# Slots by source padded to pairs of tiles instead of quads, in a four-layer graph network

### Which function is being tuned?

```python
edge_index = jnp.stack([src, dst])
x = x + L0(relu(layernorm(x)), ...)      # sums by dst
x = x + L1(relu(layernorm(x)), ...)      # sums by dst
x = x + L2(relu(layernorm(x)), ...)      # sums by dst
# the last layer sums by src
h = relu(layernorm(x))
i, j = edge_index[0], edge_index[1]      # i = src, j = dst
msg = h[j] + (edge_attr_16 @ We + be)
agg = jax.ops.segment_sum(msg, i, num_segments=12500)
y = (1.0 + eps) * h + agg
y = relu(y @ W1 + b1) @ W2 + b2
x = x + layernorm(y) * gamma + beta
```

### What was edited?

The padding unit of the slots by source becomes two tiles in place of four. By the formula for QUADS there are 1,664 units and 416 groups where there were 880 and 440. A group of eight tiles then holds four sums in place of two; all four stand in one PSUM bank (four slices of 81 words, 128 words apart), where each of the two had a bank of its own. VectorE makes four adds a group, and a turn of eight groups has 32 places to load into registers in place of 16. The first stage counts 1,664 units, and the padding tile `padq` is half as wide. In `scatter_messages` the two turned one-hot buffers move to another place in SBUF, as the table of places is longer.

```diff
-QT = 4
+QT = 2
 RING2 = 8
 OWN = 2
 LENT = 2
@@ scatter_messages
     goal = [b.take(G, I32) for _ in range(RS)]
-    hot_t = [b.take(G * LANES // 2, BF16) for _ in range(2)]
+    over = Buffers(spare, RS * G * TERM)
+    hot_t = [over.take(G * LANES // 2, BF16) for _ in range(2)]
@@ source_sums
     GQ = G // QT
 
-    ps = [[psum[:, 512 * (GQ * q + u):512 * (GQ * q + u) + MW] for u in range(GQ)] for q in range(RING)]
+    ps = [[psum[:, 512 * q + P * u:512 * q + P * u + MW] for u in range(GQ)] for q in range(RING)]
```

### What did one profiled run look like?

How to read it: one execution, slowest core, us unless ns; L and a number is a source line. 1 busy time by engine, 2 the same in 40 slices (tenths; PEclk the granted TensorE clock), 3 DMA queues, 4 the chain that set the end, 5 groups by cost and what they waited for, 6 DMA issues and landing times. The chain is left out here.

```text
span 28454.7 us, 259974 instructions
## 1 busy us (share of the span) xinstructions
PE 14662.3 (52%) x74513; PEld 12301.9 (43%) x74514; DVE 10374.9 (36%) x14927; ACT 2481.5 (9%) x6161; POOL 15724.4 (55%) x16724
## 2 busy tenths in 40 slices
PE   3555554455555555555555565555555533333336
PEld 1333332355555555555555545555555422222236
DVE  7666666322222222222222232222222333333346
ACT  2000000000000000000000010000000021211237
POOL 3666666555555554555555525555555466666667
PEclk6555555555555555555555565555555566666668
DMA  2222222111111111111111121111111122222237
GB/s 98 79 80 79 79 77 62 49 43 45 43 45 45 43 45 41 43 44 44 44 43 45 43 95 45 43 45 45 43 45 43 43 69 70 69 70 69 69 119 244
DMA packets 977824, 1768.43 MB, mean 62 GB/s; under 512 B 330709, under 2 KB 439157, under 8 KB 977221
## 3 DMA queue, kind: packets, MB, share of 16 engines
q1 hardware_dynamic: 467604, 1113.69, 12.1%
q0 software_dynamic: 506528, 652.41, 9.5%
q10 hardware_dynamic: 3600, 1.13, 0.0%
HBM read 1263.51 MB, written 502.56 MB: 62 GB/s over the span
## 5 line engine op out<-in xcount | busy, mean ns | idle before, releaser
L1211 PE MATMUL psum<-arena 128*128 128x64 f32 x38112 | 8522.3, 404 | 6882.4 <-issue 6777.1
L1211 PEld LDWEIGHTS psum<-arena 128*128 128x128 f32 x38112 | 8650.7, 328 | 7456.2 <-issue 7381.7
L1115 POOL DMA_INDIRECT arena<-table,arena x6352 | 6018.9, 948 | 5546.7 <-DMA arena<-rec 3431.3
L1157 DVE TENSOR_TENSOR arena<-arena,psum 128x1024 f32 x1191 | 1454.9, 1222 | 12367.9 <-remote 10569.6
L1115 POOL DMA_INDIRECT arena<-ptable,arena x3176 | 3014.7, 949 | 2764.3 <-DMA arena<-rec 1786.0
L706 POOL DMA_INDIRECT rec<-arena x3125 | 2991.9, 957 | 2183.5 <-issue 1833.6
L1276 POOL DMA_INDIRECT rec<-arena x3176 | 3043.4, 958 | 1993.1 <-issue 997.3
L1138 DVE TENSOR_TENSOR arena<-psum,arena 128x2048 f32<-128x2048 f32 x1191 | 2719.3, 2284 | 0.0
L483 PE MATMUL psum<-arena 128*128 128x196 bf16 (+1 forms) x4375 | 1379.1, 429 | 2150.8 <-DVE arena L614 1238.1
L1364 PE MATMUL psum<-arena 128*128 x6352 | 1011.7, 321 | 2670.4 <-ACT arena L1336 1734.6
L1364 PEld LDWEIGHTS psum<-arena 128*128 128x128 bf16 x6352 | 739.0, 116 | 2912.5 <-issue 2753.4
(11 more groups left out here) (216 smaller groups left out, 10180.2 us busy)
## 6 DMA issues: line engine op xcount, KB each, us to landing
arena<-rec SPq DMA_DIRECT2D x297, 1408.0 KB
arena<-rec SPq DMA_DIRECT2D x440, 488.0 KB
arena<-in_edge SPq DMA_DIRECT2D x625, 232.0 KB
arena<-rec SPq DMA_DIRECT2D x400, 352.0 KB
arena<-table,arena POOLq DMA_INDIRECT x6352
rec<-arena POOLq DMA_INDIRECT x6301
table<-arena SPq DMA_DIRECT2D x196, 512.0 KB
arena<-ptable,arena POOLq DMA_INDIRECT x3176
```

Of the source, the lines that this page charges most:

```text
L1115: nc.gpsimd.indirect_dma_start(rows[q][:, j * D:(j + 1) * D], None, tab, bass.IndirectOffsetOnAxis(ap=idx[:, j, field:field + 1], axis=0)) ...
L1157: v.tensor_tensor(sums, sums, ps[q % 2], ALU.add).then_inc(s_add, 1)
L1211: last = nc.tensor.matmul(ps[q % 2][:, bass.ds(ats[j] + h * D, D)], hot[q % HB][:, at:at + P], rows[q][:, j * D:(j + 1) * D], start=False, ...
```

### How long did it take before?

| what | value |
|---|---|
| median of 3 runs | 28451.17 us (28450.12 to 28460.19) |
| profiled execution: time, span | 28456.47 us, 28454.7 us |
| mean granted TensorE clock | 0.542 |
| busy, whole span | PE 14662.3, DVE 10374.9, ACT 2481.5, POOL 15724.4 us |
| 27700 to 27900 us: busy | PE 140.89, DVE 130.17, ACT 156.91, POOL 166.40 us |
| 27700 to 27900 us: DMA | 0.83 of 16 engines, 287 GB/s |
| 28100 to 28300 us: DMA | 0.82 of 16 engines, 287 GB/s |
| adds of line 1418 | 880, from 27584.2 to 28344.1 us |

### What did the forecast say?

VectorE, with almost no slack, was taken to bound the sums by source: a turn of 14.07 + 5.8 + 3.4 - 0.3 = 23.0 us, 52 making 1196 us against 774, 422 us longer; plus 3 us, 28,876 us, range 28,690 to 28,940.

### Faster or slower?

New time over old: 1.0158, so slower.

The changed kernel took 28895.85 us (median of 8 runs, 28883.28 to 28904.65), the kernel before in the same session 28447.14 us (8 runs, 28413.74 to 28494.81). The ratio is 1.0158, 95% interval 1.0147 to 1.0169: slower by 449 us. The profiled execution took 28880.26 us, its span is 28878.1 us.

What follows compares the result with a forecast made beforehand.

Steps and rivals of the forecast that it cites:

- The load goes by register: Sums by source: loading 32 places a turn, not 16, at 0.21 us a register, adds 3.4 us a turn.
- The two adds: Sums by source, VectorE: two more chained adds a group, 0.36 us apart, cost 0.72 us a group, 5.8 us a turn.
- Little slack: Sums by source: VectorE has almost no slack in its turn; it absorbs perhaps 0.3 us of the added work.
- The turn before: Sums by source before the change: 14.07 us a turn of eight groups, 774 us for the stage.
- The dropped groups: Sums by source: 24 of 440 groups, three turns of 14.07 us, fall away and save 42 us.
- The first stage: Extra quad counting in the first stage costs a few us at most, counted as 3 us.
- The strongest way to be not slower: Reads from HBM hide VectorE's added work, turns stay 14.07 us: 28,409 us; faster 1%, within 0.2% 2%.

### Why was the prediction right?

The prediction said 28,876 us; the kernel took 28,895.85 us. Its mechanism was right, and some of its terms were off by a little.

**The cause.** The change dropped 24 of 440 groups, but it doubled two pieces of VectorE's work that depend on the number of sums: the adds, from two to four a group, and the places loaded into registers, from 16 to 32 a turn of eight groups. VectorE set the pace of this stage already, so both landed on the time almost in full. The stage of the sums by source went from 759.9 to 1201.8 us. In the changed kernel, with the load halved alone it took 1026.2 us, with the adds halved alone 906.5 us, and with both halved 719.1 us.

**The load goes by register: right.** The prediction divided the idle 3.4 us before each turn's first add by the 16 registers of the load, got 0.21 us each, and put 32 at 3.4 us more. Measured were 6.93 us before the first add with 32 registers and 3.39 us with 16 in otherwise the same kernel. The load itself, by the view of its line, takes 7.14 and 3.62 us: 223 and 226 ns a register. So the prediction's 3.4 us more a turn was 3.55 us. The Trainium skill's "Runtime: NRT & Kernel Launch", section "Instruction fetch mechanics", gives about 200 ns a register, for loads from HBM; this load reads SBUF, and 223 ns is near that figure, 12% above it.

**The two adds: right in kind, a little small.** The prediction took the spacing of two chained adds, 0.36 us in the one pair it read, and not their busy time of 0.24 us, and counted 5.8 us a turn. Over the whole stage of the changed kernel the spacing is 0.38 us in the mean, so 16 more adds take 6.1 us of VectorE's turn. On the time, halving the adds alone gave back 5.68 us a turn; putting them back where only 16 places are loaded cost 5.91 us. By busy time the forecast would have been 16 x 0.24 = 3.8 us a turn and some 100 us too little over 52 turns.

**Little slack: right, but the size was a guess.** The prediction let slack (time of VectorE's turn that new work can fill) absorb 0.3 us a turn, with no row behind the figure. From one turn's first add to the next one's, the turn went from 13.92 us to 23.28 us (means over the stage by the traces, first and last turns left out): 9.36 us more, where the two costs make 6.1 + 3.55 = 9.65 us. So 0.3 us a turn was indeed absorbed. Hardly any of it was VectorE waiting, as its adds waited 3.2 us for TensorE in the whole stage before. VectorE's one-hots became shorter instead, from 268 to 256 ns each, which for 32 a turn is an estimated 0.4 us. That the 0.3 us came out is luck.

**The turn before: a little large.** The prediction took 14.07 us for it and 55 x 14.07 = 774 us for the stage, although the adds that it read ran for 759.9 us; 13.92 us is the measured turn. The stage after was forecast at 52 x 23.0 = 1196 us and measured at 1201.8 us. These two differences, 14 and 6 us, are the 20 us by which the forecast of 422 us for the stage fell short of the measured 441.9 us.

**The dropped groups: right.** They were put at 42 us. With the load and the adds both halved, which takes both costs away again, the stage was 40.8 us shorter than before the change, and the kernel took 0.9983 of the time before (0.9974 to 0.9993).

**The first stage: too small to see.** Three microseconds were put down for counting more units. The first scattering of records begins at 315.7 us in the changed kernel's trace and at 318.0 us in that of before, so nothing was added up to there.

**The strongest way to be not slower** was that the reads from HBM set the pace and hide VectorE's new work. It had something for it, as ScalarE waited 178 us for reads. The kernel before with only its load doubled, its other work unchanged, was slower by a ratio of 1.0061 (1.0038 to 1.0084), some 176 us, where this way allowed none to speak of. The reads were late because their buffers were freed late: they fell from 288 to 170 GB/s with the change, while ScalarE's waiting for them grew from 114 us in 650 us to 518 us in 1050 us, and they were back at 288 GB/s with the load and the adds both halved. The queue that issues the reads waited for TensorE to free a buffer in both kernels, 1.2 us a read before the change and 2.4 us after it.

**Not the PSUM bank.** The kernel before with its two sums in one bank took 1.0001 of its time (0.9991 to 1.0010). Four sums in one bank were in the run with both costs halved, which was faster than the kernel before.

**Left open.** The medians differ by 449 us and the two profiled executions by 423.4 us; outside the stage the profiled changed kernel is 18.5 us quicker. Both are within the spread of the runs, and no run tells whether a part of them belongs to the change. Halving the adds alone shortened the stage by 295.3 us, 22 us less than was expected; 15.7 us of waiting for TensorE and an estimated 5 us of longer one-hots explain nearly all of it. Why one-hots take 256 ns in the mean in one kernel and 268 ns in the other is not shown.

### What carries over to other kernels?

Before padding is cut by a finer unit, count what is paid per unit: here 5.5% fewer groups were worth 41 us, and twice as many sums a group cost 483 us. Price dependent instructions by the distance of their starts, taken over many of them, and not by their busy time. Where an engine that sets the pace is idle by "issue" at a regular interval, find the code line that runs there and read the view of that line: a register load in a loop is not counted as busy, but stands there with its length. When several engines wait for each other in a ring, the one to speed up is the one whose idle time no other engine ends; a DMA that is "waited for" while its rate falls is a victim.

### What did the runs show of the hardware?

A register load on VectorE has hardly any fixed part: 3.62 us for 16 registers and 7.14 us for 32. VectorE starts none of its later instructions in that time, and idled 6.93 us a turn in the changed kernel. The rest of the stage stood still with it. VectorE makes a group's one-hots only two groups ahead of that group's adds, so TensorE does two groups (48 matmuls) and then has nothing to multiply. TensorE in order of time, changed kernel, around one load:

```profile
28093.87 3.04 PE L1484 MATMUL psum<-arena 128*128 128x81 bf16 x48 [0.31 <-DVE arena L1426]
28104.82 5.21 PE L1484 MATMUL psum<-arena 128*128 128x81 bf16 x72 [7.92 <-DVE arena L1426]
```

The cost of an add depends on who follows. In the rows of VectorE the first one-hot of a group starts 0.15 us after the start of the last add (0.24 us long), which it does not wait for; an add that waits for the add before it starts 0.38 us after that one (four in a row last 1.39 us). Here are the four adds of a group as one row, then the last of them by itself and the one-hots behind it, changed kernel, VectorE in order of time:

```profile
28079.44 1.39 DVE L1419 TENSOR_TENSOR arena<-arena,psum 128x81 f32 x4 [6.93 <-issue]
...
28080.59 0.24 DVE L1419 TENSOR_TENSOR arena<-arena,psum 128x81 f32 x1
28080.74 0.57 DVE L1426 TENSOR_SCALAR arena<-arena 128x128 bf16<-128x128 bf16 x3
```

The Trainium skill's "VectorE: DVE Perf Modes", section "The DRAIN you can't avoid", says that a semaphore after each of eight copies cost nothing extra. No run here takes the wait alone away, so this case does not test that. What its trace shows is that an instruction held by the wait starts 0.14 us after the end of the add, and one not held 0.09 us before it. In the trace a register operation of 57 ns stands between the end of one add and the start of the next, and how the 0.23 us divide between the two is open.

TensorE's granted clock in 27700 to 28200 us fell from 0.86 of full speed, before the change, to 0.71, with its busy time down from 348.09 to 245.12 us in the 500 us. Both are means of a stretch in which the clock goes between its two levels, 1.2 and 2.4 GHz. No cost of it shows, as no add of the changed kernel waited for TensorE.
